# A graph network's attention passes: ScalarE makes 32 message pieces per batch instead of 16, VectorE one product less in layer 1 and half a product less in layer 2

## What was changed

ScalarE makes 32 pieces a batch, and they are whole halves: the third and fourth half in layer 1 (8 slots x 4 heads), the fourth half in layer 2 (4 slots x 8 heads). VectorE makes `MADE` halves: 2 in layer 1, 3 in layer 2. In layer 1 `weigh(t, 1, 0)` goes. In layer 2 the half-sized `weigh(t, 1, 1)` between `add(t, 0)` and `add(t, 1)` goes. The waits for messages go by halves: those made by VectorE wait on `weighted`, those made by ScalarE on `pieced`, each half for its own 16 pieces in layer 1.

```diff
-    PIECES = 16
-    OWN = HALF_U - PIECES // H
+    PIECES = 32
+    HALF_PIECES, MADE = HALF_U * H, (B - PIECES // H) // HALF_U
...
                         if g % 2 == 0:
-                            pool.wait_ge(weighted, b * 4 + (n * 2 + h + 1))
-                            if n == h == 1:
-                                pool.wait_ge(pieced, b * PIECES + PIECES)
+                            half = n * 2 + h
+                            if half < MADE:
+                                pool.wait_ge(weighted, b * MADE + (half + 1))
+                            else:
+                                pool.wait_ge(pieced, b * PIECES + (half - MADE + 1) * HALF_PIECES)
...
                     act.wait_ge(exp_out, b * 2 + 2)
-                    for j in range(HALF_U + OWN, U):
+                    for j in range((MADE - 2) * HALF_U, U):
                         for h in range(H):
...
                         pe.wait_ge(hot_out, b * 4 + (half + 2))
-                        pe.wait_ge(weighted, b * 4 + (half + 9))
-                        if half == 3:
-                            pe.wait_ge(pieced, b * PIECES + 3 * PIECES)
+                        if half < MADE:
+                            pe.wait_ge(weighted, b * MADE + (2 * MADE + half + 1))
+                        else:
+                            pe.wait_ge(pieced, b * PIECES + (2 * PIECES + (half - MADE + 1) * HALF_PIECES))
...
                 def weigh(t, n, h):
-                    chunks = OWN if n == h == 1 else HALF_U
-                    if not chunks:
-                        return
-                    at = slice(h * HALF_U, h * HALF_U + chunks)
+                    at = slice(h * HALF_U, (h + 1) * HALF_U)
...
                     tile_of(t, 7)
-                    weigh(t, 1, 0)
+                    if MADE > 2:
+                        weigh(t, 1, 0)
                     add(t, 0)
-                    weigh(t, 1, 1)
                     add(t, 1)
```

More of the change, by code:

```diff
@@ L2229, in _ @@
                 dve.sem_inc(hot_out, 1)
-                dve.sem_inc(weighted, 8)
+                dve.sem_inc(weighted, 2 * MADE)
                 dve.sem_inc(pieced, 2 * PIECES)
@@ L2340, in weigh @@
                                       rows[:, t[1] * 2 + n, at, D:2 * D].rearrange("p j (h d) -> p j h d", h=H),
-                                      messages[:, n, at, :, HD].unsqueeze(3).to_broadcast([P, chunks, H, HD]), ALU.mult
-                                      ).then_inc(weighted, 2 if (n, h, OWN) == (1, 0, 0) else 1)
+                                      messages[:, n, at, :, HD].unsqueeze(3).to_broadcast([P, HALF_U, H, HD]), ALU.mult
+                                      ).then_inc(weighted, 1)
                 def batch(t, first, left):
```

## What the kernel has to compute

```
# layer 1 (layer 2 alike, with a bias per edge and head added to the score)
score = sum(q_att[etype, dst] * k[src], axis=-1) * pri / sqrt(d_k)
m     = segment_max(score, dst);  ex = exp(score - m[dst])
alpha = ex / segment_sum(ex, dst)[dst]
agg   = segment_sum(alpha[..., None] * v_msg[etype, src], dst)
```

## Baseline

| what | us |
| --- | --- |
| median of 3 runs | 8723.02 |
| lowest and highest | 8722.58, 8727.03 |
| the profiled execution | 8725.18 |
| its span, first to last instruction | 8723.5 |
| layer 1's batches, first `rescale` to last | 2863.7 to 4123.5 |
| layer 2's batches, first `rescale` to last | 4808.1 to 6163.0 |

### Its profile

One profiled execution on the slowest core, in us unless ns is written; L12 is line 12 of the kernel. 1 busy time (PEld: TensorE's weight loads), 2 busy tenths in 40 slices (PEclk: granted clock), 3 DMA queues, 4 the chain that ended last, 5 costly groups with the idle time before them and its releaser, 6 DMA issues. The chain is left out here.

```text
span 8723.5 us, 142237 instructions
## 1 busy us (share of the span) xinstructions
PE 6405.4 (73%) x31317; PEld 4565.4 (52%) x31318; DVE 4559.1 (52%) x11244; ACT 2577.1 (30%) x7206; POOL 4201.5 (48%) x3741
## 2 busy tenths in 40 slices
PE   7466666645798777777695777777599577776898
PEld 5344444433365555555384555555488455554666
DVE  7433333325422788887525888888611433333333
ACT  0244444422222233332231322222323122222333
POOL 1388888860000666665051666666022277775000
PEclk9888888876799899998797889899699788776899
DMA  3599999981033766666143666666233344444000
GB/s 144 141 189 188 186 189 190 188 168 65 21 135 131 206 203 204 203 202 159 45 137 117 199 193 198 196 195 193 67 132 110 101 132 132 131 132 90 20 11 18
DMA packets 626337, 1235.20 MB, mean 142 GB/s; under 512 B 110797, under 2 KB 392365, under 8 KB 614452
## 3 DMA queue, kind: packets, MB, share of 16 engines
q0 software_dynamic: 312368, 732.65, 35.6%
q1 hardware_dynamic: 307300, 494.77, 17.8%
q10 hardware_dynamic: 6560, 6.55, 0.2%
HBM read 1001.98 MB, written 231.59 MB: 141 GB/s over the span
## 5 line engine op out<-in xcount | busy, mean ns | idle before, releaser
L2019 POOL DMA_INDIRECT rows<-l_kv,index_staged x1728 | 1756.9, 1017 | 1516.3 <-issue 722.0
L1044 POOL DMA_INDIRECT gcn_sums<-out,target x806 | 1313.7, 1630 | 284.5 <-issue 159.6
L2125 PE MATMUL sum<-messages,hot 128*128 128x260 f32 (+1 forms) x3456 | 1112.0, 464 | 251.6 <-DVE sums L2283 181.4
L2923 POOL DMA_INDIRECT rows<-l_h,index_staged x864 | 827.4, 958 | 337.4 <-issue 225.3
L2125 PEld LDWEIGHTS sum<-messages,hot 128*128 128x128 f32 x3456 | 718.0, 224 | 419.4 <-DVE sums L2283 192.2
L2102 PE MATMUL q<-queries,spread 128*128 x5184 | 745.0, 281 | 191.9 <-DVE rows L2253 112.5
L1064 PE MATMUL g<-same,hot 128*128 128x128 f32 x1612 | 316.7, 372 | 531.6 <-DVEq L1122 498.3
L2102 PEld LDWEIGHTS q<-queries,spread 128*128 128x128 bf16 x5184 | 478.1, 99 | 417.8 <-issue 295.2
L2253 DVE TENSOR_TENSOR rows<-q,rows 128x512 f32<-128x512 f32 x864 | 571.6, 682 | 188.6 <-DMA rows<-l_kv,index_staged 175.0
L3027 PE MATMUL sum<-rows,hot 128*128 128x258 f32 x1728 | 622.6, 509 | 16.8 <-issue 11.5
L1064 PEld LDWEIGHTS g<-same,hot 128*128 128x128 f32 x1612 | 288.7, 276 | 629.1 <-issue 577.2
(11 more groups left out here) (463 smaller groups left out, 11312.7 us busy)
## 6 DMA issues: line engine op xcount, KB each, us to landing
window<-gcn_rows SPq DMA_DIRECT2D x806, 128.0 KB
rel<-slot_rel SPq DMA_DIRECT2D x324, 256.0 KB
l_kv<-stage SPq DMA_DIRECT2D x26, 2048.0 KB, 6.3
src_row<-in_src_row SPq DMA_DIRECT2D x62, 832.0 KB
first_part<-in_L_ffn_first SPq DMA_DIRECT2D x32, 1030.0 KB
rows<-l_kv,index_staged POOLq DMA_INDIRECT x1728
edge_attr<-in_attr SPq DMA_DIRECT2D x124, 208.0 KB
parts<-gcn_sums SPq DMA_DIRECT2D x35, 640.0 KB
```

What stands on the lines that cost most here:

```text
L1044: pool.indirect_dma_start(out=copies[m], out_offset=bass.IndirectOffsetOnAxis(ap=target[:, u, j:j + 1], axis=0), in_=out[:, u, j, :], in_o ...
L2019: pool.indirect_dma_start(out=rows[:, u * 2 + n, j, :], out_offset=None, in_=table, in_offset=bass.IndirectOffsetOnAxis(ap=staged[:, u, n ...
L2125: ins = pe.matmul(sum_ps[g % 2][:, 0:W], hot[:, n, j, :], messages[:, n, j, :, :].rearrange("p h d -> p (h d)"), start=r == 0, stop=r == R ...
L2923: pool.indirect_dma_start(out=rows[:, u * 2 + n, j, :], out_offset=None, in_=table, in_offset=bass.IndirectOffsetOnAxis(ap=staged[:, u, n ...
```

## Timing with the edit

Run time went down by 1.1%.

The changed kernel takes 8631.94 us (median of 3 runs, 8621.43 to 8638.02) against 8723.02: 91 us less, a ratio of 0.989 with a 95% interval from 0.987 to 0.992. The prediction said 8634, faster. The profiled execution took 8621.43 us, its span is 8619.7.

A forecast was written before the change was run, and what follows sets the result against it. It took a chain between engines, with no engine full, to bound the kernel. 60 (wait) + 41 (clock) - 11 (given back) - 1 (ends) = 89 us off 8725.18 gave 8636, as median 8634; range 8606 to 8680.

The forecast's parts named there:

- The wait that goes: Layer 1: `weigh(t, 1, 0)` leaves the loop, so `add(t, 0)` starts 1.13 us sooner; 53 x 1.13 = 60 us.
- the first step: Layer 1, behind `turn_scores`: TensorE's pause of 1.15 us, waiting for `add(t, 0)`, shrinks to about nothing.
- The clock: Layer 1, matmuls behind the pauses around `turn_scores`: TensorE stays at full clock more often; 41 us, bounds nothing to 68.
- The step that failed: Layer 1: clock stays up in 6 of 10 of 50 batches, each worth 1.37 us; granted clock over 0.95.
- my two cases: Layer 1: clock stays up in a good part (8605 to 8655), or falls as often as before (8655 to 8680).
- The second rival: Layer 1: clock falls as often, only later or for other pauses; 8655 to 8680 us, at best 8664; chance 0.25.
- its sign: Layer 1: a clock of 0.93 with a batch of 22.6 us would mean the second case.
- What is given back: Layer 1: GpSimd's gathers and late rows take back 0.2 us a batch, 11 us; bounds 0 and 0.5 (26 us).
- ScalarE: Layer 1: 32 pieces take 7.84 us, covered by idle time before `keep_ends`; cost nothing, 1.5 us of cover left.
- Layer 2: Second `add` can start 0.3 us earlier, but nothing waits for it; 0 us, bounds 0 and 16.
- The ends of the passes: Last batch of layer 1: the last `add_up` may wait for the pieces; 0 to 3.9 us, taken as 1.

The follow-up runs named there:

- e3: Kernel before, 16 pieces and product kept, with `add(t, 0)` ahead of `weigh(t, 1, 0)` in layer 1; 8662.92 us, ratio 0.9932.
- e4: Kernel before with 16 idle matmuls filling TensorE's pause behind `turn_scores` in layer 1, waits unchanged; 8698.14 us, ratio 0.9970.
- e5: Changed kernel with 20 idle matmuls on TensorE ahead of `turn_hot(t, 1, 0)` in layer 1; 8633.20 us, ratio 0.9899 to the kernel before.
- e9: Changed kernel with both adds, then the product, ahead of the three register loads in layer 2 alone; 8491.11 us, ratio 0.9732 to the kernel before.
- e11: Changed kernel with gathered rows of half the length in layer 1, as many gathers; 8624.49 us, ratio 0.9886 to the kernel before.
- e2: The change in layer 2 alone (16 pieces in layer 1, 32 in layer 2), against the kernel before; 8734.22 us, ratio 1.0008.
- e10: Kernel before, 16 pieces, adds ahead of VectorE's products (layer 1: loads, adds, product; layer 2: adds, both products, loads); 8557.46 us, ratio 0.9806.

## Afterwards

### Why the prediction came out right, point by point

**The wait that goes: right, and the product itself had no term.** TensorE's pause of 1.15 us went in each batch, as the first step said; e3 shows that it is the place of `add(t, 0)` that matters. The 60 us of TensorE's standing still are gone, but not all of them reach the time (below). The order alone is worth 64 us, and e4's 29 for the clock are part of these. Another 33 come from the product, which in e3 still stands ahead of `add(t, 1)` and the scans: there `turn_ends` comes 2.8 us after `turn_scores`, in the changed kernel 2.2.

**The clock: the term stands, its mechanism was wrong.** The step that failed is "I expect the clock to stay up more often, in 6 of 10 of those 50 batches", with the mean in layer 1 over 0.95. It is 0.93. In the clock's record, in the 53 batches of layer 1, it falls 38 times (49 before), and is at 1.2 GHz for 162 us in all (200 before). What changed is where: before, 39 of the 49 falls came within 3 us after `turn_scores`, in the pause or on the eight matmuls behind it; now 36 of the 38 come 13.6 to 17 us after it, behind the pause between the two `turn_hot`. The eight matmuls take over 2.5 us in 1 of 53 batches, before in 43. e4 shows that full clock on them is worth 29 us, 0.56 a batch, although the order stayed; e5, that low clock at the new place costs nothing. So neither of my two cases, the clock that stays up or one that falls as before, was the right pair: the falls moved, and the loop of the batch is rid of them. The second rival had the place, "for other pauses", and priced it wrongly; of its sign, a clock of 0.93 with a batch of 22.6, only the clock came true. The size was too small as well: the eight matmuls take 2.04 us on average instead of 3.17, 60 us in 53 batches, where I priced 41 for 30 batches.

The Trainium skill, "TensorE: Matmul & The Clock Gate", section "Why this matters for your kernels", would have the clock unmoved by pauses as short as these. The runs do not agree: filling one pause with 1.06 us of matmuls (e4) took the fall off the matmuls behind it, and taking a pause of 2.22 us out of layer 2 (e9) raised the clock from 0.90 to 0.98.

**What is given back: the right place, sized at a third.** I took 0.2 us a batch for GpSimd, 11 us, bounds 0 to 0.5. VectorE's waits for rows grew by 0.86 us a batch. From `turn_scores` to `turn_ends`, the mean over layer 1's batches went from 4.5 to 2.2 us, the batch only from 23.77 to 22.07, so 2.3 - 1.7 = 0.6 a batch, 32 us, were given back, more than the upper bound of 26. The size was missed because I counted that a late start would be absorbed by VectorE's pause before the last `multiply`; the lateness showed at `multiply(after, 2)` instead, in 51 batches (10 before). I named GpSimd's own pace as the cause, and its rows fit: 16 gathers of 0.95 with 0.30 between them are 20.0 us, and with the longer first one and its wait of 1.46 they leave 0.4 of the batch's 22.07. It is not shown to be the whole cause. In e4 the batch is 23.21 us, which leaves GpSimd more room, and yet of 1.1 us by which the same stretch shortens only 0.56 reach the batch; and e11 shows that two thirds of the wait at `multiply(after, 2)` go with the bytes, though the batch hardly gains.

The Trainium skill, "Perfetto Trace Analysis", section "DMA Optimizations", tells such a case by an issuing engine that looks busy while the DMA engines are not, and would spread the issue over other engines. e11 agrees with the sign, DMA engines 44% busy and VectorE still waiting for rows; no run here tried the remedy.

**ScalarE: right.** 32 pieces take 7.74 us (7.84 expected), and its idle time ahead of `keep_ends` is 113.2 / 52 = 2.2 us a batch, where 1.5 was expected. Nothing waits for a piece in the 52 batches from 2870 to 4020.

**Layer 2: right for the change, blind for the kernel.** The change is worth nothing there (e2). But the same rows that I used for it have TensorE idle for 2.22 us ahead of its eight matmuls, with the product of 1.14 us and register loads of 1.0 between reduction and `add`, and I took that place as given. e10 makes 2.2 us a batch of it and e9, with the pieces, 2.45, more than the whole change.

**The ends of the passes: right.** The last `add_up` of layer 1 waits 1.7 us for the pieces, inside the 0 to 3.9:

```profile
4036.68 1.99 PE L2128 MATMUL sum<-messages,hot 128*128 128x260 f32 x8 [1.74 <-ACT messages L2077]
```

The sum was 60 + 41 - 11 - 1 = 89 and the result 91. That it holds so closely is luck: the gain was taken too small, 101 us for a stretch that shortened by 2.3 us a batch, 122 us, about half of it the pause and half the matmuls at full clock; what is given back was taken too small by as much, 11 for 32, and the two errors cancel. The sign, the layer and the pause that goes are not luck.

### What to carry to other kernels

Before work is moved to another engine, try the order: here an accumulation that frees a PSUM bank belongs ahead of a product that nobody waits for. This alone was worth 64 of the 97 us in layer 1, and in layer 2, together with three register loads that moved behind the product, 2.23 us a batch. What a low clock costs is read at the stretch in which it falls, not from its mean: it mattered on the eight matmuls that others wait for (29 us in e4) and not behind the later pause (e5). And small sequencer work (here three register loads, 1.07 us) has to stand behind an instruction long enough to hide it, since it becomes a stall of its own when the long one is moved away. When a stretch of the loop gets shorter, count on a part being given back: here 0.6 of 2.3 us.

### What the runs showed of the hardware

TensorE's clock falls behind pauses of 1 to 2 us (1.15 in the earlier trace rows, 1.86 in the changed kernel), and takes its new place when the pauses move: 49 falls in 53 batches of layer 1 before, 38 with one pause less but at another point, 12 with the last pause cut to half by idle matmuls (e5). A gather takes GpSimd nearly the same time for rows of half the length (1.024 us on average against 0.992 for 2 KB rows), so its price there is by the gather and not by the byte. How long VectorE waits for the rows did change with the bytes, at one of two places (e11).
